# The mask of the second layer's self-attention maxima: added by a TensorE product instead of by VectorE

## What was changed

The mask of the maxima tiles of layer 2 is added in PSUM by a second product, of `identb` with `MB`, as for the score tiles; VectorE then takes the same `tensor_reduce` with negation as for the other layers. The `tensor_tensor_reduce`, its scratch tile, its wait on the scratch, the negation of the maxima and its semaphore go.

```diff
@@ scratch tile @@
-        biased = KC[:, 0, :, :].rearrange("p j n -> p (j n)")[:, 2 * J * NC:2 * J * NC + 2 * L].rearrange(
-            "p (a n) -> p a n", a=2)
@@ TensorE: maxima_of @@
-                u = 64 * n + a
+                l, u = 1 + n // B, 64 * n + a
...
-                mm(PS[:, BANK_A[a % 2], :], QZs[n % 2][i][:, j, P * t:P * t + P], KSs[n % 2][:, j, :]).then_inc(
-                    S["a_ready"], 1)
+                ins = mm(PS[:, BANK_A[a % 2], :], QZs[n % 2][i][:, j, P * t:P * t + P], KSs[n % 2][:, j, :],
+                         stop=l != 1)
+                if l == 1:
+                    ins = mm(PS[:, BANK_A[a % 2], :], identb[:, :], MB[:, t, :], start=False)
+                ins.then_inc(S["a_ready"], 1)
@@ VectorE: maximum_of @@
-                if n < B:
-
-                    if 64 * n + a >= 2:
-                        dve.wait_ge(S["a_used"], 64 * n + a - 1)
-                    v.tensor_tensor_reduce(biased[:, a % 2, :], PS[:, BANK_A[a % 2], :], MB[:, t, :], 1.0, TAKEN, ALU.add, ALU.max,
-                                           mneg[:, t, 2 * j + i:2 * j + i + 1]).then_inc(S["a_used"], 1)
-                    return
                 v.tensor_reduce(mneg[:, t, 2 * j + i:2 * j + i + 1], PS[:, BANK_A[a % 2], :], AX.X, ALU.max,
                                 negate=True).then_inc(S["a_used"], 1)
@@ VectorE: ahead of maxima_parts @@
                             dve.wait_ge(S["a_used"], 64 * n + 32 * half + 32)
-                            if n < B:
-                                heads = mneg[:, :, 8 * half:8 * half + 8]
-                                v.tensor_scalar(heads, heads, -1.0, None, ALU.mult).then_inc(S["a_minus"], 1)
-                                dve.wait_ge(S["a_minus"], 2 * n + half + 1)
                             maxima_parts(mneg[:, :, 8 * half:8 * half + 8], m3h[:, half], S["a_m"], 2 * n + half)
```

More of the change, by code:

```diff
@@ L235, in build @@
             zf_yb zf_x zf_gate_ps zf_gate zf_up_ps zf_hid silu_ready ctx_rstd_ready stats_ctx stored late_consts
-            late_rows b_ready b_exp b_pv b_u a_ready a_used a_minus a_m a_mTps a_mT rows_low rows_high f_qkps f_rope f_q f_k f_qpart
+            late_rows b_ready b_exp b_pv b_u a_ready a_used a_m a_mTps a_mT rows_low rows_high f_qkps f_rope f_q f_k f_qpart
             f_kpart k_low k_high q_low q_high v_ps v_in x_in0 c1_T c1_rec c1_on c1_onT c1_oT c1_yps c1_y c1_yb c1_x
```

## The program it belongs to

```python
def _attn(q, k, v, mask):
    scale = 1.0 / np.sqrt(HD)
    s = jnp.einsum('bqhd,bkhd->bhqk', q, k) * scale
    s = jnp.where(mask, s, jnp.finfo(s.dtype).min)
    a = jax.nn.softmax(s, axis=-1)
    return jnp.einsum('bhqk,bkhd->bqhd', a, v)
...
self_out = _attn(q, k, v, attn_mask[None, None]).reshape(b, s, d) @ attn_out_W
```

## The kernel as it stood

| what | value |
|---|---|
| median of 3 runs | 1913.02 us (1910.42 to 1914.82) |
| the profiled execution's own time | 1913.02 us |
| its span in the profile | 1911.2 us, mean granted TensorE clock 0.835 |
| busy in the span | PE 1453.5 us (76%), DVE 1131.1 us (59%), ACT 924.0 us (48%), POOL 502.8 us (26%) |
| chain that ended last | PE 53%, of it line 895 46%; DVE 16%; issue 11%; ACT 7% |
| masked maxima, line 1547, VectorE | x256 with their accumulator reads, 655.3 to 972.7 us |
| unmasked maxima, line 1550, VectorE | x512, mean 687 ns |
| masked maxima in 720 to 1100 us | mean 688 ns, and 83 ns for the accumulator read |
| products of `identb` with `MBT` | x256, mean 380 ns |
| PE waiting for cross_minus_max, 700 to 1000 us | 3.0 us, 7 times |

### One profiled run, no edit

The page is one execution under the profiler, slowest core; times in us unless marked ns, Lnnn a source line. Parts: engine busy times, 40 slices in busy tenths (PEclk is TensorE's granted clock), DMA queues, the critical chain, the costliest instruction groups (busy, mean ns, idle before and its releaser), DMA issues.

```text
span 1911.2 us, 30223 instructions
## 1 busy us (share of the span) xinstructions
PE 1453.5 (76%) x10934; PEld 624.6 (33%) x10934; DVE 1131.1 (59%) x4006; ACT 924.0 (48%) x1707; POOL 502.8 (26%) x641
## 2 busy tenths in 40 slices
PE   4124455565754379999999999999999999998756
PEld 4113343443332023333333333333333333333212
DVE  2322858584763487776757676766676666662121
ACT  0002435353541026556565666666666666666422
POOL 2011323232244530523131414232331313101010
PEclk9555566655886579999999999999999999998765
DMA  5123030301000110202020202020111111101010
GB/s 191 39 34 48 5 49 5 49 5 18 1 1 12 44 35 4 52 20 35 10 42 5 47 13 47 16 38 20 35 29 26 35 20 36 19 8 24 5 20 5
DMA packets 51869, 54.85 MB, mean 29 GB/s; under 512 B 14779, under 2 KB 47515, under 8 KB 51352
## 3 DMA queue, kind: packets, MB, share of 16 engines
q1 hardware_dynamic: 39048, 38.69, 10.5%
q0 software_dynamic: 12672, 14.23, 3.8%
HBM read 9.10 MB, written 1.05 MB: 5 GB/s over the span
## 4 chain that ended last, share of the span: by engine, by line
PE 53%; DVE 16%; issue 11%; ACT 7%; POOL 4%; DMA 4%; SPq 4%; POOLq 0%; DVEq 0%; ACTq 0%
PE PS L895 46%; PE PS L936 5%; DVE minus_max L1550 4%; ACT hidden L685 2%; DVE out_normed L1530 2%; SPq L367 2%; POOL room L561 1%; DVE cross_minus_max L1701 1%; DVE stats L1518 1%; PE PS L1111 1%; POOL room L564 1%; DMA rope<-in_rope 1%; DMA room<-out_rows 1%; DMA room<-room 1%; ACT probs L678 1%
## 5 line engine op out<-in xcount | busy, mean ns | idle before, releaser
L678 ACT ACTIVATE probs<-PS 128x512 f32<-128x512 f32 x768 | 450.8, 595 | 345.9 <-PE PS L895 339.4
L1550 DVE TENSOR_REDUCE minus_max<-PS 128x1 f32<-128x512 f32 x512 | 347.6, 687 | 220.2 <-PE PS L895 217.4
L895 PE MATMUL PS<-room 128*128 128x512 bf16 (+1 forms) x776 | 287.6, 385 | 5.3 <-DVE minus_max L1550 4.0
L895 PE MATMUL PS<-probs,values 128*32 128x256 f32 (+1 forms) x4096 | 277.8, 373 | 1.1 <-ACT probs L735 1.1
L488 POOL TENSOR_TENSOR rstd<-ve,minus_half 128x4 f32<-128x4 f32 x48 | 49.2, 1025 | 835.5 <-DVE ve L1525 835.2
L1547 DVE CUSTOM_DVE_ANT_0 ctx_keys_stacked<-PS,self_bias 128x512 bf16<-128x512 f32 x256 | 172.1, 688 | 92.9 <-PE PS L895 90.4
L685 ACT ACTIVATE hidden<-PS 77x512 f32<-77x512 f32 x192 | 113.8, 593 | 89.0 <-PE PS L895 88.6
L895 PE MATMUL PS<-ctx_keys_stacked,room 48*128 48x77 bf16 (+1 forms) x1024 | 75.1, 213 | 94.9 <-issue 52.7
L895 PE MATMUL PS<-k_stacked,q_stacked 48*64 48x64 bf16 (+1 forms) x704 | 92.5, 287 | 63.1 <-DMA k_stacked<-qk_parts 25.5
L895 PEld LDWEIGHTS PS<-probs,values 128*32 128x32 f32 (+1 forms) x4096 | 88.2, 123 | 150.0 <-issue 99.0
L895 PE MATMUL PS<-out_channels,weights 128*128 128x512 f32 x184 | 108.5, 703 | 14.5 <-ACT probs L792 9.2
(11 more groups left out here) (210 smaller groups left out, 2349.6 us busy)
## 6 DMA issues: line engine op xcount, KB each, us to landing
k_stacked<-qk_parts POOLq DMA_DIRECT2D x144, 32.0 KB, 2.8
room<-qk_parts SPq DMA_DIRECT2D x144, 32.0 KB
room<-qk_parts POOLq DMA_DIRECT2D x144, 32.0 KB, 3.2
room<-room SPq DMA_DIRECT2D x72, 64.0 KB
room<-room POOLq DMA_DIRECT2D x72, 64.0 KB, 4.7
weights<-in_wpack SPq DMA_DIRECT2D x1, 4480.0 KB
q_stacked<-qk_parts SPq DMA_DIRECT2D x48, 64.0 KB
k_stacked<-qk_parts SPq DMA_DIRECT2D x48, 64.0 KB
```

The lines of the kernel that those rows point to most:

```text
L678: a_.activation(GP[:, 4 * (grp % 2) + p % 4, :], PS[:, BANK_B[p % 2], :], ACT.Exp).then_inc(S["b_exp"], 1)
L895: return t_.matmul(o, a, m, start=start, stop=stop, **kw)
L1550: v.tensor_reduce(mneg[:, t, 2 * j + i:2 * j + i + 1], PS[:, BANK_A[a % 2], :], AX.X, ALU.max, negate=True).then_inc(S["a_used"], 1)
```

## On the chip

The kernel now needs 1.6% more time.

| | before | changed |
|---|---|---|
| median | 1912.64 us (1910.42 to 1914.82, 4 runs) | 1943.49 us (1941.39 to 1945.84, 4 runs) |
| the profiled execution's span | 1911.2 us | 1941.3 us |
| mean granted TensorE clock in it | 0.835 | 0.851 |

The ratio of the changed kernel to the one before is 1.0162, 95% interval 1.0144 to 1.018: 30.9 us slower. Measured a second time it was 1942.27 us against 1913.3 us, ratio 1.015 (1.0126 to 1.0173).

The account below looks back on a forecast made before the run. The prediction took TensorE, with no time to spare in slots 0 to 3, to set the end: 1913.0 + 43.9 - 6 + 3 = 1953.9 us. It predicted 1953 us, between 1940 and 1962 us.

Parts of the forecast that it names:

- the main cause: Slots 0 to 3: TensorE has no time to spare, so added products lengthen the path that sets the end, 43.9 us.
- All three terms of its sum: 43.9 us for products in slots 0 to 3, 6 us back from filled waits, 3 us for slot -1.
- The price of a product: Slots 0 to 3: each of 204 added products costs TensorE 0.215 us at the full clock, 43.9 us.
- The part that comes back: Added work fills time in which TensorE waited for VectorE, and short gaps: an estimated 6 us back.
- 3.7 us of waits for the masked maxima: Time in which TensorE waited for VectorE at the changed maxima, counted as room for added work: 3.7 us.
- short gaps: Further short gaps of TensorE in the same places as the maxima waits, to be filled by added work; no size given.
- 8 us at half clock: Slot -1: 52 tiles at 0.86 us in place of 0.70 us, 8 us; nothing if full clock came sooner; 3 us taken.
- The other side: Earlier clock quickens projections ahead of slot 0, stalls in slots 1 to 3 swallow all 44 us: about 1908 us; faster 3%.

## Looking back

### Why the prediction was right, and where its terms missed

The forecast was 1953 us, between 1940 and 1962 us, slower with a chance of 95%; the time was 1943.5 us. The direction and the main cause held; the sum of 1953.9 us came out 10 us too high. All three terms of its sum, and the part that it left out, erred to the same side, so no error was made good by another, and the time lies only 3.5 us above the lower bound.

**The main cause held: TensorE had no time to spare.** The pipeline's steps are called slots; 204 of the 256 masked maxima tiles lie in slots 0 to 3, the other 52 in slot -1 ahead of them. In slots 0 to 3 TensorE is busy nearly without a pause, so a product moved onto it is paid almost in full, and what it takes from VectorE returns next to nothing. The masked stage (from the layer norm near the end of slot -1 to the one in slot 3) took 299.92 us before, with TensorE busy for 287.14 us of it, and 334.42 us with the change, +34.50 us. With the 256 products added and VectorE's tensor_tensor_reduce left in place the stage took 335.01 us, nearly the same. With VectorE's lighter form and no products it took 298.89 us: the relief alone is worth 1.0 us.

**The price of a product held.** It was put at 204 products of 0.215 us, 43.9 us. When the product was issued twice, the second 204 cost 43.40 us, 0.213 us each. The Trainium skill, "TensorE: Matmul & The Clock Gate", section "Wait — 56ns, not 53.3ns?", gives 215.7 ns from start to start for such a product at the full clock; the trace agrees, with 0.21 to 0.22 us between starts.

**The part that comes back was sized too small, and one of its rows was misread.** The forecast took 6 us back; 8.9 us came back (43.40 - 34.50). Of these 0.8 us come from the earlier full clock at the start of the stage (with the added products in slot -1 alone it took 299.16 us), 0.6 us from VectorE's lighter form (335.01 against 334.42 us), and 7.5 us are added work in time in which TensorE had waited. The forecast had counted 3.7 us of waits for the masked maxima and 3.0 us for the cross maxima. TensorE's three longest groups of waits in slots 0 to 3 of the kernel before (702 to 984.5 us; total us, times, longest us):

```profile
PE PS L895 <- DVE cross_minus_max L1701: 3.0, 7, 0.7
PE PS L895 <- ACT hidden L685: 1.5, 2, 1.1
PE PS L895 <- DVE minus_max L1547: 0.9, 3, 0.3
```

and all of them in the changed kernel (700 to 1018.5 us):

```profile
PE PS L893 <- issue: 3.3, 21, 0.2
PE PS L893 <- ACT probs L676: 0.2, 1, 0.2
```

Of the 3.7 us only 0.9 us lie in these slots. The rest are two waits at the end of slot -1, where VectorE sets the pace, and they stay: 2.15 and 0.57 us ahead of the maxima products at 699.82 and 700.78 us before, 1.92 and 0.35 us with the change. In their place 1.5 us of waiting for ScalarE were there to fill, which the forecast named only among "short gaps". All six groups before come to 6.3 us, and 0.2 us are left; the 21 short gaps put down to issue are about what missing records of products leave.

The idle column does not show a stall whole, which can account for the rest of the 7.5 us; that was read at single places, not added up. In the kernel before, two points with VectorE busy on the rotary products took 2.78 us where undisturbed ones take 1.97 us, and with the two added products they took 2.46 us against 2.41 us undisturbed. The idle column showed 0.32 us for a stall of 0.49 us (0.70 us between starts, 0.21 us of work), since the modelled end of a matmul lies behind the start of the next one. The Trainium skill, "TensorE: Matmul & The Clock Gate", section "🔬 Part 2: What happens when you issue a matmul", says that matmuls stay in program order and only weight loads are pulled ahead; the trace agrees here: a maxima product that waits for its bank holds up all that stands behind it for these 0.49 us.

**Slot -1 cost next to nothing, where 3 us were put down.** The forecast weighed 8 us at half clock against nothing if the full clock came sooner. It came sooner: in 670 to 680 us the granted clock was 0.50 before (1.2 GHz) and 1.00 with the change (2.4 GHz). VectorE went on at 0.70 us a tile. With the products in slot -1 alone most of that slot took 1.10 us more, the stretch behind it 0.84 us less, and the kernel reached slot 3 0.12 us later than the one before.

**Not foreseen: 3.6 us less behind the masked stage.** From slot 3 to the last layer norm the kernel before took 907.34 us and the changed one 903.73 us, for the same work. It is a balance. In three stretches between layer norms the kernel before took 1.42, 1.48 and 3.46 us more, and there it has dips of the clock that the changed one lacks. In the last two stretches it took 2.74 us less (90.78 against 93.52 us; the granted clock of the last was 0.57 before and 0.55 with the change). Windows over two of the three dips in the kernel before,

```profile
1285.00:1295.00 10.00, 9.08 (x61) 3.60 (x61) 6.75 (x15) 3.59 (x6) 0.21 (x1) 0.83 0.01 2
...
1740.00:1756.00 16.00, 14.45 (x71) 5.56 (x72) 4.37 (x11) 6.59 (x10) 0.98 (x3) 0.68 0.07 10
```

and of the changed kernel over the same work:

```profile
1319.10:1329.10 10.00, 8.88 (x72) 3.57 (x76) 7.48 (x17) 4.38 (x8) 0.18 (x1) 1.00 0.01 2
...
1771.20:1787.20 16.00, 13.78 (x89) 5.87 (x92) 4.70 (x12) 10.19 (x15) 0.96 (x3) 1.00 0.06 9
```

(The third number from the right is the granted clock: 0.83 and 0.68 before, 1.00 with the change.) How the change brings this about was not found.

The terms as measured: 43.4 - 8.9 in the masked stage, -0.4 ahead of it, -3.6 behind it, 30.5 us at the last layer norm, against 40.9 in the forecast's sum.

**The other side was not near.** It needed stalls that swallow all 44 us and an earlier clock that gives time back. The stalls swallowed 7.5 us, and the earlier clock gave back 0.8 us, about what slot -1 had lost.

### What to carry to other kernels

Before work is moved between engines, find the stretch where it runs and measure from start to start of the same work on the engine that gets it: where the time between is filled by issued work with no rest, each added instruction costs its full distance of starts (0.213 us here), whatever the whole-kernel busy share (76% here) says. Count as waits to fill only those in the stages where that engine sets the pace: of 3.7 us counted here, 2.8 us lay in a stage paced by the other engine, and stayed. Stalls of an in-order engine are to be read from the distance of starts, not from the idle column, which showed 0.32 us of 0.49 us. And where a small difference in the whole time is judged, cut both kernels at the same instructions: here the whole time ascribed 12.6 us to a change of VectorE's work that was worth 0.6 us in its own stage.

### What the runs showed of the hardware

- Behind the masked stage all eight profiles hold the same work, and took between 903.29 and 915.04 us, with stretches in which the granted clock fell from 2.4 to 1.2 GHz. One such fall came directly behind a pause of TensorE of 1.65 us (the products added beside VectorE's old form), while the changed kernel, with a pause of 1.66 us at the same place, kept 2.4 GHz: the same pause has gone either way. Where the dips lie was nearly the same in both profiles of a kernel: over the same 20 us the changed kernel has 1.00 and the one with products beside VectorE's old form 0.66. One and the same kernel, with VectorE's new form and without the products, ran from 1905.93 us at a mean clock of 0.841 to 1920.14 us at 0.831. What makes them come and go was not found: neither the products nor VectorE's form decides it alone, since kernels with either have them, and so has the kernel before.
- VectorE's fused add and maximum over 128x512 took 688 ns and the read of the accumulator 83 ns more, yet two tiles started 1.40 us apart in slot -1, and ten plain reduces took 7.01 us, also 0.70 us each: the read overlaps the fused operation (one began at 656.58 us, 0.61 us into an operation of 0.69 us), and the plain reduce is not faster.
